# Expert numbers of the second layer: one register load for eight tiles, without assertion

### Which function is being tuned?

```
x = x + s * silu(ffn(xn))        # four times, with other branches each time
```

```
(weights, experts) = sparse_mixer_top2(xn @ gate_w.T)
y = sum over the two chosen e of  weight * ((silu(xn @ w1[e].T) * (xn @ w3[e].T)) @ w2[e].T)
```

### What was edited?

`up` no longer loads one number for each tile. When j is a multiple of eight it loads eight numbers into eight registers with one load on PE, and the seven passes behind it take theirs from `chosen`. The bounds 0 and 7 are still told to the compiler, but no instruction asserts them at run time. The table `tile_e` is moved by up to three columns, so that it begins at a multiple of four columns (16 bytes). Nothing else is touched.

```diff
         over1 = take_band(N1P * EXPERTS).rearrange("p (j e) -> p j e", e=EXPERTS)
+        o_band += -o_band % 4
         tile_e = take_band(N1P).bitcast(I32)
...
             chosen = {}
+            PER_LOAD = 8
+            assert N1P % PER_LOAD == 0
...
             def up(j):
-                chosen[j] = e = pe.value_load(tile_e[0:1, j:j + 1], min_val=0, max_val=EXPERTS - 1)
+                if j % PER_LOAD == 0:
+                    _, several = nc.values_load_multi_w_load_instructions(
+                        tile_e[0:1, j:j + PER_LOAD], engines=[mybir.EngineType.PE], min_val=0, max_val=EXPERTS - 1,
+                        skip_runtime_bounds_check_because="route1_tiles writes the minimum of a sum of comparisons and the last expert")
+                    chosen.update(zip(range(j, j + PER_LOAD), several))
+                e = chosen[j]
                 pe.wait_ge(*MOE.at("xlo", j + 1))
```

### Where does the old version spend its time?

The page is one execution under the profiler, slowest core; times in us unless marked ns, Lnnn a source line. Parts: engine busy times, 40 slices in busy tenths (PEclk is TensorE's granted clock), DMA queues, the critical chain, the costliest instruction groups (busy, mean ns, idle before and its releaser), DMA issues.

```text
span 883.8 us, 13365 instructions
## 1 busy us (share of the span) xinstructions
PE 730.7 (83%) x4706; PEld 365.7 (41%) x4720; DVE 674.3 (76%) x1330; ACT 498.7 (56%) x726; POOL 381.3 (43%) x378
## 2 busy tenths in 40 slices
PE   6986886888879995887999998994876788888887
PEld 2333642333336663432444443451222344444444
DVE  3988378799945663778898943488898898989996
ACT  5796353777764442562566663558353355554464
POOL 0000205466753552420100000017997998999960
PEclk9997796899998996795999998988699899999999
DMA  9500000001025114600000000204447354545451
GB/s 355 234 1 0 4 0 1 1 20 32 23 73 160 37 38 157 170 1 1 1 2 2 3 2 1 101 28 143 159 152 185 130 177 158 169 176 181 146 167 48
DMA packets 41186, 75.99 MB, mean 86 GB/s; under 512 B 8431, under 2 KB 26296, under 8 KB 40096
## 3 DMA queue, kind: packets, MB, share of 16 engines
q1 hardware_dynamic: 36800, 67.41, 23.2%
q0 software_dynamic: 4320, 7.72, 2.6%
HBM read 59.28 MB, written 17.01 MB: 86 GB/s over the span
## 4 chain that ended last, share of the span: by engine, by line
PE 37%; DVE 30%; ACT 15%; issue 14%; DMA 2%; SPq 1%; POOL 1%; DVEq 0%; ACTq 0%; POOLq 0%
DVE band L2027 5%; DVE arena L2020 5%; DVE ttr_out L939 4%; DVE xq L939 3%; PE ps L749 3%; DVE arena L925 3%; ACT ps L1906 2%; PE ps L1359 2%; PE ps L1342 2%; PE ps L614 2%; PE ps L295 2%; DVE arena L908 1%; PE ps L1763 1%; PE ps L727 1%; PE ps L708 1%
## 5 line engine op out<-in xcount | busy, mean ns | idle before, releaser
L2020 DVE TENSOR_TENSOR_SCAN arena<-ps,arena 128x1024 f32<-128x1024 f32 x64 | 146.6, 2291 | 21.8 <-ACT ps L1906 9.4
L816 ACT ACTIVATE arena<-ps 128x1024 f32<-128x1024 f32 x128 | 124.4, 1024 | 43.7 <-PE ps L738 27.0
L1906 ACT ACTIVATE ps<-arena,negA 128x1024 f32<-128x1024 f32 x64 | 71.5, 1118 | 101.3 <-DVE arena L2020 100.5
L1763 PE MATMUL ps<-band,w 128*128 128x512 f32 x256 | 122.7, 602 | 0.0
L925 DVE TENSOR_REDUCE arena<-ps 128x4 f32<-128x1024 f32 x64 | 76.0, 1217 | 11.5 <-PE ps L716 10.4
L2099 POOL TENSOR_TENSOR arena<-arena,gate 128x1024 f32<-128x1024 f32 x32 | 75.6, 2362 | 8.5 <-issue 5.5
L2027 DVE TENSOR_TENSOR band<-arena,ps 128x1024 f32<-128x1024 f32 x64 | 76.6, 1197 | 1.8 <-PE ps L1654 1.7
L2099 POOL TENSOR_TENSOR arena<-arena 128x1024 f32<-128x1024 f32 x32 | 75.1, 2363 | 3.7 <-DMA arena<-b_dram 2.0
L993 POOL COPY arena<-arena 128x128 f32<-128x128 f32 x32 | 8.5, 296 | 157.1 <-PE ps L749 139.3
L1654 PE MATMUL ps<-xq,sel 128*128 128x512 bf16 x115 | 36.6, 391 | 47.4 <-DVE band L2027 45.3
L749 PE MATMUL ps<-arena 128*32 128x256 f32 x1024 | 74.1, 411 | 0.8 <-ACT arena L816 0.8
(11 more groups left out here) (385 smaller groups left out, 1659.9 us busy)
## 6 DMA issues: line engine op xcount, KB each, us to landing
gate<-b_dram SPq DMA_DIRECT2D x32, 512.0 KB, 3.8
arena<-b_dram SPq DMA_DIRECT2D x32, 512.0 KB, 4.3
wf<-pack1f_dram SPq DMA_DIRECT2D x1, 3076.0 KB, 14.8
wf<-bias_rows SPq DMA_DIRECT2D x1, 3072.0 KB, 15.8
exp_in<-band SPq DMA_DIRECT2D x2, 1032.0 KB, 18.8
exp_out<-band SPq DMA_DIRECT2D x2, 1024.0 KB, 20.7
e_in<-band SPq DMA_DIRECT2D x2, 1024.0 KB, 25.4
arena<-e_out SPq DMA_DIRECT2D x4, 512.0 KB, 5.8
```

Source lines behind the costliest of these rows:

```text
L816: act.activation(probs[g % 2][:, 2 * pr:2 * pr + 2, :, :].rearrange("p h k n -> p (h k n)"), PAIRS[l][("S2", i, b)], ACT.Exp).then_inc(A[" ...
L1763: mm = pe.matmul(ps[:, j, :], ident, hc[i % 2][:, j * CH:(j + 1) * CH], start=False, stop=True, skip_group_check=True)
L1906: act.activation(dA_ps, dt3[:, cb, hf * HALF:(hf + 1) * HALF], ACT.Exp, scale=negA[:, cb * STATE + n:cb * STATE + n + 1]).then_inc(M["dA"], 1)
L2020: dve.tensor_tensor_scan(hst[i % 2], dA_ps, dbu[i % 4], 0.0, ALU.mult, ALU.add).then_inc(M["scan"], 1)
```

### What were the times without the change?

| | |
|---|---|
| median of three timed runs | 882.67 us |
| the three runs | 880.59, 882.67, 884.23 us |
| the profiled execution, from first to last instruction | 883.8 us |
| main loop of the experts, first `up` to last `up` in the profile | 268.5 to 332.8 us |
| reloaded results added (line 1453) in the profile | to 351.9 us |

### What was expected?

The expert loop was taken to be bound by a ring through PE's sequencer, 1.68 us a tile. Removing load and check gains 8.9 us, loads cost 2.2: 882.67 - 6.7 = 876.0 us, range 873.3 to 881.0.

### Faster or slower?

The edit saved 0.95% of the run time.

The changed kernel took 876.3 us (median of four runs, 872.56 to 878.14) against 883.45 us of the kernel before in the same rounds (880.59 to 885.29). The ratio is 0.9905, with a 95% interval of 0.9876 to 0.9934: faster by about 0.95%, some 8 us by the ratio. The forecast was 876.0 us, the sum behind it 6.7 us.

A forecast was written before the change was run, and what follows sets the result against it.

The forecast's parts named there:

- The ring: Expert loop: one round through ACT, DVE and PE's sequencer spans two tiles, 3.35 us before, 2.60 without load and check.
- the rivals: For the check-removed run's tile pace: 1.42 us if sequencer time counts fully, 1.68 if only the load counts; no chances given.
- The hole of 0.25 us in each tile: Expert loop: PE needs 1.43 us for a tile but the next starts after 1.69, leaving 0.25 us idle.
- PE's own work as the next bound: Expert loop: with the sequencer relieved, PE's 1.43 us a tile limits the gain to 0.25 us in 35 steps, 8.9 us.
- POOL's: Expert loop scatters: POOL's round of 1.70 us takes over, time stays 882.7 us; chance 0.10, including another ring.
- The stall, D - 0.16: Tiles 8, 16, 24, 32: a load lasting D stalls PE by D - 0.16; four cost 2.2 us.
- The load at the loop's head: First load, at j = 0: hidden while PE waits anyhow; about 1.0 us fits, 0.8 cost without that cover.
- The price of the load: Load of eight numbers in PE's sequencer: D is 0.37 + 0.35 = 0.72 us.
- The alignment, costed at nothing: Table shifted by up to three columns: claimed to issue no instruction, so no cost or gain was counted.
- The rival with one trip for each register: Load of eight fetches registers one after another: D 1.68 us, gain 2.0 us, 880.7 us; chance 0.20.
- The buffers of line 1410 "with 2 us to spare": Expert loop: buffers come round after four tiles, 5.7 us; scatters land in 2.56 us, so that wait stays hidden.
- The sum: Whole kernel: 8.9 us gained from the pace, 2.2 lost to four loads in the loop, 6.7 us net.

The follow-up runs named there:

- the version without a hole: Changed kernel with all five loads moved to the end of the attention stage and the integer-weight transfer started later: 873.68 us, ratio 0.9875 to the kernel before.
- the six loads of the table: Loads in the changed kernel and its variants: 4, 8, 10 and 20 numbers aligned, 8 and 10 off alignment; 0.33, 0.71, 1.13, 1.46, 2.07 and 2.54 us.
- the second profile: The changed kernel run once more without any edit, in later rounds: 875.64 us, ratio 0.9909 to the kernel before.
- half a step off: Changed kernel with its table eight bytes behind a multiple of 16 bytes, loads of eight: 35 loop steps in 57.3 us.
- eight checked: Changed kernel with bounds check and assertion back for all eight numbers of each load: 35 loop steps in 64.1 us.

### Why was the prediction right, point by point?

*The ring.* Right. The step that the whole forecast rests on, two tiles for one round through ACT, DVE and the sequencer, was tested with the check alone taken away: 1.52 us measured, 1.51 worked out, 1.42 or 1.68 by the rivals. One reading in it was loose. The 10.2 us of "issue" are not idle time of PE's matmuls: the row counts the weight loads of line 1342 with them. Asked for PE and for PEld by themselves, from 273.8 us of the kernel before, the trace says:

```profile
L1342 PE MATMUL ps<-wf,arena x36: 387/387/388, 273.9 to 332.8; 128*128 x36
...
  issue: 0.3, 1
```
```profile
L1342 PEld LDWEIGHTS ps<-wf,arena x36: 95/95/96, 273.9 to 332.8; 128*128 128x128 f16 x36
...
  issue: 10.0, 36
```

The weight loads waited for the sequencer, and the matmuls before them were still ending, as the earlier trace rows show. The hole of 0.25 us in each tile is read from the starts and stands.

*PE's own work as the next bound.* Right: 1.42 us measured, 1.43 forecast. That no other engine holds the loop at this pace is shown by the version without a hole. Of the rivals, POOL's falls with this: its scatters follow the tiles at 1.42 us.

*The stall, D - 0.16.* Right for the six loads of the table, from 0.33 to 2.54 us, within 0.03 us. The load at the loop's head was hidden, as reckoned: it ran from 266.43 us for 0.78, and the first matmul of `up` at 267.70 was released by DVE's line 1438.

*The price of the load.* The number was right, 0.72 forecast and 0.71 measured, and its working was wrong. "One trip and seven steps of 0.05" is not the law: four numbers cost no more than one, and twenty cost 1.46, not 1.27. That two trips of four cost what one trip and seven steps would is luck.

*The alignment, costed at nothing.* This is the step that failed. "The shift issues no instruction" is true, and I went no further. It is what makes eight numbers cost 0.71 us and not 2.07. With the table off the alignment the loop took 57.2 us, with it 52.2: of the 6.7 us, 5.0 hang on that line. In this kernel it moves the table by one column; without it the loads of eight would begin 12 bytes behind a multiple of 16. That start was not run; those 4 and 8 bytes behind cost the same 2.07 us. The rival with one trip for each register came nearer to the unaligned load (1.68 forecast, 2.07 measured, and a gain of 2.0 against 1.7 in the loop); what I held to be an open question about the load was decided by a line of the diff. The Trainium skill, page "Runtime: NRT & Kernel Launch", section "Instruction fetch mechanics", gives about 200 ns for a register, for loads from HBM. The 0.24 us for a number here, where the start is unaligned, agree with it roughly, though these loads read SBUF; an aligned load is cheaper than that, 0.25 us for four.

*The buffers of line 1410 "with 2 us to spare".* Wrong at the start of the loop. I took the landing time of the loop's last scatter, 2.56 us, for all of them. The first one is issued while the transfers of the loop's start are still running, and it landed after 5.1 and 5.4 us. That cost 0.5 us at tile 8 (2.40 against the 1.94 or 1.95 of a tile with a load), and 0.8 in the second profile. With one of those transfers held back it landed after 3.4 and 2.4 us. That the transfers are the cause is likely, though no run proves it: among the versions without that edit the first scatter lands sooner the longer it starts behind SP's issue of the integer weights, after 5.1 to 5.4 us when 2.5 to 3.3 us behind, 4.5 when 3.7 behind (loads of twenty), 3.1 when 5.5 behind (half a step off) and 2.2 when 6.0 behind (eight checked). The quicker loop brought this forward: at 1.68 us a tile the buffer was wanted 1 us later.

*The sum.* Forecast 8.9 - 2.2 = 6.7 us; measured in the loop 58.9 - 52.2 = 6.7. Its parts: 58.9 - 49.7 = 9.2 from the pace, by the version without a hole (8.9 forecast), 2.0 lost to loads (2.2 forecast), and 0.5 to the first scatter. That the small errors and the wait that I had not seen cancel is luck, and so is a forecast within 0.3 us of the median: the timed medians differ by 7.2 us, and the interval of the ratio allows a gain from 5.8 to 11.0. The profile of before doesn't stand for the median of its runs either, as I had written: in the other runs the timed value is about 1.8 us above the span (878.14 and 876.3 in the profiled run of the changed kernel), so its span of 883.8 belongs to some 885.6 us. The forecast took a difference from the median, and this doesn't touch it.

*Left open.* What makes the stages behind the loop differ by up to 6 us between profiles is not settled; no run here was aimed at it. The record has one relation: in the five profiles whose granted clock has a mean of 0.907 to 0.913 over the span they take 550.9 to 551.7 us, in the eight with 0.919 to 0.933 they take 545.6 to 549.2. The profiles of before and after, at 0.911 and 0.910, are of the first kind.

### What carries over to other kernels?

When a busy engine shows "issue" before an instruction, follow its sequencer's own rows and close the ring through the other engines: the ring's length divided by the tiles it spans is the pace, and what is taken out of the sequencer counts by that fraction until the engine's own work is the bound. Read registers in groups of four from 16-byte-aligned addresses, and where the numbers are known early put the loads before a wait that the engine has anyhow. An edit that issues no instruction, such as a shifted address, still has to be priced by what it does to the instructions that use it; and a transfer's landing time has to be taken from the stretch in which it is waited for.

### What did the runs show of the hardware?

- A register load's time depends on the alignment of its address: eight numbers took 0.71 us at a multiple of 16 bytes, 2.07 us 4 or 8 bytes off it; four aligned numbers took 0.33 us, as long as one.
- The same load of eight took 0.60 us in the attention stage (median of the five early ones) and 0.61 to 0.71 in the loop. The first load of a program was the longest of its kind in every run: 0.78 us for eight aligned numbers, also where it stood in the attention stage.
- In the run with eight checks PE stood idle for 2.65 us, and in the 3 us behind that pause its granted clock was 0.50 of full speed, the lower of its two levels; matmuls that took 0.38 us took 0.63, and the next tile 2.74 us instead of 1.42. Two of its four pauses were followed by such slow tiles, and behind the other two the next tile took 1.43. With loads of ten, behind a pause of 2.22 us, the granted clock was 0.60 from 287 to 291 us and the next tile took 2.75. Behind the pauses of 1.7 us with the unaligned loads of eight no such drop shows, and the next tile took 1.43. So a stall can cost more than its own length.
